# Attention values as the stationary operand in two column halves of TensorE, with the softmax sums on VectorE

**Profiler page.** One profiled execution on the slowest core, in us unless ns is written; L12 is line 12 of the kernel. 1 busy time (PEld: TensorE's weight loads), 2 busy tenths in 40 slices (PEclk: granted clock), 3 DMA queues, 4 the chain that ended last, 5 costly groups with the idle time before them and its releaser, 6 DMA issues.

```text
span 298.4 us, 6542 instructions
## 1 busy us (share of the span) xinstructions
PE 276.2 (93%) x1976; PEld 243.2 (82%) x1976; DVE 190.2 (64%) x709; ACT 165.0 (55%) x402; POOL 139.7 (47%) x231
## 2 busy tenths in 40 slices
PE   7699999999999999999886999999999999999930
PEld 7588888998888888987764898888888989988820
DVE  1648655556665677778786476667666666654566
ACT  2247887777777656655341256566565666654410
POOL 8003876666668743676760013333333333333520
PEclk9979999999999999999998699999999999999995
DMA  7279733333331110222262223333333333211886
GB/s 234 22 168 382 230 102 103 99 108 105 104 110 39 36 56 3 72 90 94 72 221 68 69 58 110 104 101 101 109 110 107 107 109 109 72 55 53 313 311 222
DMA packets 27324, 35.37 MB, mean 119 GB/s; under 512 B 8123, under 2 KB 18619, under 8 KB 27291
## 3 DMA queue, kind: packets, MB, share of 16 engines
q1 hardware_dynamic: 20688, 24.69, 26.8%
q0 software_dynamic: 3408, 9.41, 8.9%
q10 hardware_dynamic: 3195, 0.85, 1.3%
HBM read 22.07 MB, written 12.87 MB: 117 GB/s over the span
## 4 chain that ended last, share of the span: by engine, by line
PE 89%; DVE 6%; issue 2%; ACT 1%; DMA 1%; SPq 0%; POOL 0%; DVEq 0%; POOLq 0%
PE psum L952 15%; PE psum L954 14%; PE psum L953 14%; PE psum L1022 12%; PE psum L958 9%; PE psum L1011 6%; PE psum L976 6%; PE psum L1038 5%; PE psum L1005 2%; PE psum L1056 2%; PE psum L1085 1%; DVE resid L934 1%; DVE resid L930 1%; PE psum L997 1%; DMA probs<-lists 1%
## 5 line engine op out<-in xcount | busy, mean ns | idle before, releaser
L440 POOL DMA_INDIRECT results<-probs_t,place x39 | 37.4, 959 | 81.2 <-ACT probs_t L546 81.2
L766 DVE TENSOR_REDUCE row_max<-psum 128x16 f32<-128x1232 f32 x16 | 23.1, 1441 | 27.2 <-PE psum L954 27.2
L409 POOL TENSOR_TENSOR w_lo<-w_stage,w_hi 128x256 fp32r<-128x256 f32 x54 | 37.8, 729 | 5.5 <-ACT w_hi L487 5.5
L1022 PEld LDWEIGHTS psum<-vals,probs_t 128*128 128x128 f32 x320 | 38.0, 192 | 2.8 <-issue 2.7
L1022 PE MATMUL psum<-vals,probs_t 128*128 128x51 f32 x320 | 39.8, 274 | 0.0
L952 PE MATMUL psum<-w_lo,h_hi 128*128 (+1 forms) x110 | 32.0, 291 | 5.0 <-DVE h_lo L819 5.0
L531 ACT ACTIVATE act_s<-psum,share 128x256 f32<-128x256 f32 x39 | 18.5, 475 | 32.2 <-PE psum L954 32.2
L400 POOL DMA_INDIRECT lists<-rows,dest x32 | 31.7, 991 | 9.5 <-issue 7.6
L819 DVE TENSOR_TENSOR h_lo<-psum,h_hi 128x256 fp32r<-128x256 f32 x55 | 23.3, 423 | 20.0 <-ACT h_hi L462 19.9
L952 PE MATMUL psum<-w_lo,x_hi 128*128 (+1 forms) x82 | 36.0, 439 | 0.0
L954 PE MATMUL psum<-w_hi,x_hi 128*128 (+1 forms) x82 | 32.4, 395 | 0.0
(11 more groups left out here) (162 smaller groups left out, 670.9 us busy)
## 6 DMA issues: line engine op xcount, KB each, us to landing
w_stage<-in_ffn SPq DMA_DIRECT2D x27, 256.0 KB, 2.7
probs<-lists SPq DMA_DIRECT2D x39, 131.0 KB, 2.1
w_hi<-results SPq DMA_DIRECT2D x7, 512.0 KB, 7.1
out_x<-resid SPq DMA_DIRECT2D x7, 256.0 KB, 2.3
lists<-pad_rows SPq DMA_DIRECT2D x9, 131.0 KB, 2.7
x_t<-in_xt SPq DMA_DIRECT2D x1, 896.0 KB, 9.8
resid<-in_x SPq DMA_DIRECT2D x1, 896.0 KB, 10.8
x_t<-in_xt SPq DMA_DIRECT2D x1, 768.0 KB, 4.9
```

What stands on the lines that cost most here:

```text
L409: pool.tensor_tensor(w_lo[:, to], w_stage[:, of], w_hi[:, to].bitcast(F32), ALU.subtract).then_inc(s["split_lo"], 1)
L440: pool.indirect_dma_start(results, bass.IndirectOffsetOnAxis(ap=place[:, j:j + 1], axis=0), y_rows[:, cols(par)], None).then_inc(b_out[par ...
L766: dve.tensor_reduce(v3(row_max[:, :], 4)[:, :, 0:HEADS_PER_BANK], score_view, axis=AXX, op=ALU.max).then_inc(s["maxed"], 1)
L1022: last = mm(o_b[:, head_base(c) * HV:(head_base(c) + VHEADS) * HV], probs_t[:, cols(c, P)], vals[:, cols(batch * CHUNKS + c, VHEADS * HV)] ...
```

**Starting point.**

- median of three runs: 299.77 us
- profiled execution, its own time: 300.18 us
- span of the profile: 298.4 us
- TensorE busy, matmuls: 276.2 us (93%)
- TensorE weight loads: 243.2 us (82%)
- VectorE busy: 190.2 us (64%)
- ScalarE busy: 165.0 us (55%)
- GpSimd busy: 139.7 us (47%)
- value products, L1022, 320 passes: 39.8 us, 274 ns each
- TensorE's share of the chain that ended last: 89%

**Task.**

```python
x = x + xattn(layernorm(x), ctx)      # x: 2 x 1024 x 256, ctx: 2 x 77 x 256, 16 heads of 16
x = x + moe(layernorm(x))             # 8 experts, top 2, and a shared expert; hidden size 256

def xattn(query, kv):
    q, k, v = query @ w_q.T, kv @ w_k.T, kv @ w_v.T            # each split into heads of 16
    attn = softmax(einsum('bqhd,bkhd->bhqk', q, k) / 4)
    return einsum('bhqk,bkhd->bqhd', attn, v).reshape(B, T, 256) @ w_o.T
```

**Patch.** The masked values become the stationary operand, and the transposed probabilities move. Heads are taken in four windows of four (64 output columns); window `w` writes PSUM partitions 64 to 127 for odd `w` and 0 to 63 for even `w`. A chunk of keys that straddles two windows is multiplied twice, so there are 13 products in place of 10; their order alternates between the halves. The result comes out transposed. The sums of the exponentials are taken by VectorE from `probs`, in two halves; VectorE inverts them, GpSimd spreads each over its head's 16 columns, TensorE transposes the result, ScalarE copies it out, and VectorE multiplies. The values of the second batch entry are masked into the same buffer, at `i == 8`, once the first eight tiles have been read.

```diff
+WINDOWS = HEADS // VHEADS                                   # VHEADS = 4
+WINDOW_OF = tuple(P * c // KEYS // VHEADS for c in range(CHUNKS))
+STRADDLING = tuple(c for c in range(CHUNKS) if min(P * c + P - 1, HEADS * KEYS - 1) // KEYS // VHEADS > WINDOW_OF[c])
+VALUE_PAIRS = tuple((c, WINDOW_OF[c]) for c in range(CHUNKS)) + tuple((c, WINDOW_OF[c] + 1) for c in STRADDLING)
+VALUE_ORDER = (((0, 0), (2, 1), (1, 0), (3, 1), (2, 0)),
+               ((4, 2), (4, 1), (5, 2), (7, 3), (6, 2), (7, 2)),
+               ((8, 3), (9, 3)))
...
+            def inverse_widened(t):                         # GpSimd, first thing in iteration t + 1
+                pool.wait_ge(s["inv_done"], t + 1)
+                need(pool, s["spread_ps"], t)
+                pool.tensor_copy(v3(inv_e[:, :], HEADS), row_inv[:, :].unsqueeze(2)
+                                 .to_broadcast([P, HEADS, HD])).then_inc(s["inv_wide"], 1)
...
                 if live(i - 1):                             # ScalarE
-                    copied(attn_t[:, :], a_b[:, 0:DIM], "at_ps", i, "at_out")
+                    copied(inv_b[:, :], a_b[:, 0:DIM], "spread_ps", i, "spread_out")
...
-            def divided(t):                                 # VectorE
-                heads = v3(o_b[:, 0:HEADS * HV], HEADS)
-                dve.wait_ge(s["pv_ps"], t + 1)
-                dve.reciprocal(row_inv[:, :].unsqueeze(2), heads[:, :, HD:HV]).then_inc(s["inv_done"], 1)
-                dve.wait_ge(s["inv_done"], t + 1)
-                tt(v3(attn[:, :], HEADS), heads[:, :, 0:HD],
-                   row_inv[:, :].unsqueeze(2).to_broadcast([P, HEADS, HD]), ALU.mult).then_inc(s["normed"], 1)
+            def sums(t, g):
+                half = HEADS // 2
+                dve.wait_ge(s["exped"], 2 * t + g + 1)
+                need(dve, s["inv_done"], t)
+                dve.tensor_reduce(row_sum[:, cols(g, half)], v3(probs[:, cols(g, HALF_COLS)], half),
+                                  axis=AXX, op=ALU.add).then_inc(s["summed"], 1)
+
+            def inverse(t):
+                dve.wait_ge(s["summed"], 2 * t + 2)
+                need(dve, s["inv_wide"], t)
+                dve.reciprocal(row_inv[:, :], row_sum[:, :]).then_inc(s["inv_done"], 1)
+
+            def weighted(t):
+                dve.wait_ge(s["pv_ps"], t + 1)
+                dve.wait_ge(s["spread_out"], t + 1)
+                tt(attn_t[:, :], o_b[:, 0:DIM], inv_b[:, :], ALU.mult).then_inc(s["weighted"], 1)
...
-                if live(i - 1):                             # VectorE's loop, behind ranks_picked
-                    divided(i - 1)
                 if live(i + 1):
                     stats_first(i + 1)
                 g = group_ending(i - MASKS)
                 if g is not None:
                     route_masks(g)
+                sums(i, 0)
                 if live(i + 1):
                     query_low(i + 1)
                     stats_mean(i + 1)
                     stats_variance(i + 1)
+                if live(i - 1):
+                    weighted(i - 1)
+                sums(i, 1)
+                inverse(i)
+                if i == TILES_PER_BATCH:
+                    values(1)
...
-            def attended(t, lo=0, hi=CHUNKS):               # TensorE
-                for c in range(lo, hi):
-                    last = mm(o_b[:, head_base(c) * HV:(head_base(c) + VHEADS) * HV],
-                              probs_t[:, cols(c, P)], vals[:, cols(batch * CHUNKS + c, VHEADS * HV)],
-                              start=c == 0, stop=c == CHUNKS - 1, skip_group_check=True)
+            def attended(t, groups):
+                for n in groups:
+                    for c, w in VALUE_ORDER[n]:
+                        pair = VALUE_PAIRS.index((c, w))
+                        first = c == min(a for a, b in VALUE_PAIRS if b == w)
+                        last = mm(o_b[VW * (w % 2):VW * (w % 2 + 1), cols(w // 2, P)], vals[:, cols(pair, VW)],
+                                  probs_t[:, cols(c, P)], start=first, stop=False, skip_group_check=True)
...
             def projected(t):
-                pe.wait_ge(s["at_out"], t + 1)
+                pe.wait_ge(s["weighted"], t + 1)
...
-                    attended(i - 1, 0, VALUE_SPLIT)         # TensorE's loop: scores(i), this, peaks(i)
+                    attended(i - 1, (0, 1))
...
-                    attended(i - 1, VALUE_SPLIT, CHUNKS)    # behind peaks(i), before shifted(i)
+                    attended(i - 1, (2,))
...
-                    attn_transposed(i - 1)                  # behind the first four chunks' transposes
+                    inverse_spread(i - 1)
```

More of the change, by code:

```diff
@@ L30 @@
 PCOLS = CHUNKS * P
-VHEADS = 3
-VN = CHUNKS * VHEADS
+VHEADS = 4
 VW = VHEADS * HD
-HV = HD + 1
-VALUE_SPLIT = 8
+WINDOWS = HEADS // VHEADS
+WINDOW_OF = tuple(P * c // KEYS // VHEADS for c in range(CHUNKS))
+STRADDLING = tuple(c for c in range(CHUNKS) if min(P * c + P - 1, HEADS * KEYS - 1) // KEYS // VHEADS > WINDOW_OF[c])
+VALUE_PAIRS = tuple((c, WINDOW_OF[c]) for c in range(CHUNKS)) + tuple((c, WINDOW_OF[c] + 1) for c in STRADDLING)
+VN = len(VALUE_PAIRS) * VHEADS
+VALUE_ORDER = (((0, 0), (2, 1), (1, 0), (3, 1), (2, 0)),
+               ((4, 2), (4, 1), (5, 2), (7, 3), (6, 2), (7, 2)),
+               ((8, 3), (9, 3)))
 SPLIT_FROM, SPLIT_PARTS = 2, (3, 3, 3, 3, 3, 3, 3, 2, 2, 2)
@@ L82 @@
 TURNED_BANK = (0, 2, 3)
-def head_base(c):
-    return min(P * c // KEYS, HEADS - VHEADS)
 def group_ending(t):
@@ L173, in layer_kernel @@
     wq_c, wo = (sb(n, KT * DIM) for n in ("wq_c", "wo"))
-    attn_both = sb("attn_both", 2 * DIM)
-    wq, attn, attn_t = attn_both[:, :], attn_both[:, 0:DIM], attn_both[:, DIM:2 * DIM]
+    attn_t, inv_e, inv_b = (sb(n, DIM) for n in ("attn_t", "inv_e", "inv_b"))
     gate = sb("gate", KT * EXPERTS)
@@ L184, in layer_kernel @@
     k_lo = sb("k_lo", BATCH * 2 * BANK_COLS, F32R)
-    vals = sb("vals", BATCH * VN * HV)
+    vals = sb("vals", VN * HD)
     ident = sb("ident", P)
@@ L206, in layer_kernel @@
     q_hi, q_lo = sb("q_hi", DIM, F32R), sb("q_lo", DIM, F32R)
-    row_max, row_inv = sb("row_max", P), sb("row_inv", HEADS)
+    row_max, row_sum, row_inv = sb("row_max", P), sb("row_sum", HEADS), sb("row_inv", HEADS)
     peak_t, of_head = sb("peak_t", P, F32R), sb("of_head", BANK_COLS, F32R)
@@ L212, in layer_kernel @@
     probs, probs_t = sb("probs", PCOLS), sb("probs_t", PCOLS)
+    wq = probs[:, 0:KT * DIM]
     th, score, ranked, top8 = (sb(n, 4 * EXPERTS) for n in ("th", "score", "ranked", "top8"))
@@ L261, in layer_kernel @@
         "ln1_step rstd1_done q_ps q_high q_low s_ps maxed peak_ps peak_out shifted exped pt_ps pt_out "
-        "pv_ps inv_done normed at_ps at_out o_ps x1_done ln2_step rstd2_done xn2_done "
+        "pv_ps summed inv_done inv_wide spread_ps spread_out weighted o_ps x1_done ln2_step rstd2_done xn2_done "
         "t2_ps t2_out gate_ps tanh_g route_step rank_ps rank_read place_step dest_done "
@@ L364, in _ @@
                                ALU.add).then_inc(s["masked"], 1)
[L366 to L371, removed]
+            for n, (c, w) in enumerate(VALUE_PAIRS):
+                cut(val_mask[:, cols(n, VHEADS)], ALU.is_ge, 0.0, P * c - KEYS * VHEADS * w, [-KEYS, VHEADS], 1)
+            pool.wait_ge(s["masked"], 4 + len(VALUE_PAIRS))
+            for n, (c, w) in enumerate(VALUE_PAIRS):
+                cut(val_mask[:, cols(n, VHEADS)], ALU.is_ge, 0.0, KEYS * VHEADS * w + KEYS - 1 - P * c,
                     [KEYS, VHEADS], -1)
@@ L413, in _ @@
             for i in range(TILES):
+                if live(i - 1):
+                    inverse_widened(i - 1)
                 for t in SCATTERS.get(i, ()):
@@ L424, in _ @@
                     low_part(n)
+            inverse_widened(TILES - 1)
             scatter(8)
@@ L454, in _ @@
             act.dma_start(ctx_t, ctxt).then_inc(s["ctx_in"], 16)
-            act.dma_start(wq[:, :], wqt).then_inc(s["wq_in"], 16)
+            act.dma_start(wq, wqt).then_inc(s["wq_in"], 16)
             act.dma_start(wv, wvt).then_inc(s["wv_in"], 16)
@@ L475, in exponentials @@
                     act.wait_ge(s["rstd1_done"], i + 1)
+                need(act, s["summed"], 2 * i - 1 + g)
                 act.activation(v3(probs[:, cols(g, HALF_COLS)], 2),
@@ L583, in _ @@
             normed_rows(TILES - 2)
-            copied(attn_t[:, :], a_b[:, 0:DIM], "at_ps", TILES, "at_out")
+            copied(inv_b[:, :], a_b[:, 0:DIM], "spread_ps", TILES, "spread_out")
             logits(TILES - 3)
@@ L603, in values @@
                 dve.wait_ge(s[f"v_in{b}"], 32)
[L604 to L609, removed]
+                need(dve, s["pv_ps"], b * TILES_PER_BATCH)
+                to, source = v3(vals[:, :], len(VALUE_PAIRS)), v3(v_rows[b], CHUNKS)
+                heads = v3(val_mask[:, :], len(VALUE_PAIRS))
+                for a, n, first, step in ((0, CHUNKS, 0, 1),) + tuple(
+                        (CHUNKS + m, 1, c, 1) for m, c in enumerate(STRADDLING)):
```

(47 more changed lines are left out.)

**After the run.** Run time went up by 4.0%.

The changed kernel takes 311.83 us (median of 10 runs, 310.05 to 312.79) against 300.03 us (10 runs) for the kernel before: 1.0398 times the time, 95% interval 1.0363 to 1.0434. It is slower, and outside the predicted range.

A forecast was written before the change was run, and what follows sets the result against it. It took TensorE to bound every attention tile, 7.76 us without an idle stretch. Ordinary tiles nil, routing tiles 4 to 5 us more and the tail nil gave 304 us, range 298.5 to 311.

The forecast's parts named there:

- Ordinary tiles nil: Attention tiles without routing work: a gain of at most 0.2 us against 0.2 to 0.3 lost before the projection, net nil.
- Little of the gain can be had: Value products: the first sixteen passes cover the row maximum, four cover ScalarE's copy, so at most 0.2 us a tile gained.
- The halves beside each other, or 0.6 to 0.8 us more: 26 value passes a tile: about 1.6 us if column halves overlap; one by one, 0.6 to 0.8 us more than now.
- the forecast 0.9 us: Value products: time saved a tile if the two column halves run beside each other, at about 1.6 us for 26 passes.
- the serial case: Value products: the column halves run in series, 0.6 to 0.8 us more a tile, the kernel then about 311 us.
- Routing tiles, or the second batch's values, lose an estimated 0.5 us each: Roughly nine attention tiles, with less VectorE idle time (1.23 us for routing): 0.5 us lost each, 4 to 5 us in all.
- The tail nil: The stage behind the last attention tile: neither gain nor loss from the change.

**Why the prediction was wrong.**

It forecast the right direction and too small a size: 304 us, with 311 as the upper bound, against 311.83.

**The main cause.** In most tiles the projection now waits for a chain that did not exist: ScalarE copies the spread inverses, VectorE multiplies, and only then can TensorE project. Each ordinary tile went from 7.76 to 8.18 us. With that chain moved ahead in twelve tiles, and nothing else changed, an ordinary tile took 7.74 us, the attention 4.3 us less, and the kernel 308.93 us. In fourteen of the fifteen intervals (the first has no projection) 0.42 us would be an estimated 5.9 of the 10.6 us that the attention lost. The second cause is the masking of the second batch's values in tile 8: one interval grew from 7.76 to 11.45 us, and with the masking moved to tiles 3 and 4 it was 8.17. The third is VectorE's two sums, 0.79 us each: with 8 of 77 keys summed the attention took 3.0 us less, none of it in ordinary tiles and 2.2 of it in the interval of the masking.

**"Ordinary tiles nil": the step that failed.** It set a gain of 0.2 us against a loss of 0.2 to 0.3. The loss of 0.29 us ahead of the projection was sized rightly, and the transpose of the maxima did start 0.15 us earlier. Two things were left out. The first projection pass behind a wait has no weight load done ahead of it (projection to next scores 1.06 us against 0.96). And passes over 64 columns stand further from their neighbours of another shape than those over 128 did: the four value passes behind the transpose of the maxima start 0.26 us after it in place of 0.12, and the subtraction 0.20 us after the last of them. Together transpose to subtraction takes 0.84 us in place of 0.65. So 0.19 stood against the gain of 0.15, nothing was left against the loss, and an ordinary tile grew by 0.42 us where nil was forecast. The first part, the link, is shown by the run that moved it; the second is read from the traces.

**"Little of the gain can be had": right.** The value passes ahead of the transpose of the maxima took 1.83 us before. Now the last of the 22 starts 1.47 us behind the first, and the transpose 0.20 behind that, at 1.68. The row maximum, which lies beside them, would have let it start at 1.62 (it ends 1.57 behind the first pass, and where it ended late, the transpose started 0.05 behind it). With the link and the masking moved and the sums over 8 keys the ordinary tile is 7.75 us, the same as before the change: the faster value products are worth nothing there.

**"The halves beside each other, or 0.6 to 0.8 us more": they did run beside each other.** The passes of before were read as 124 ns apart; 16 in 1.83 us are 114. The 22 passes start 70 ns apart on average, (1.74 - 0.27) / 21, but in two chains side by side, and in either chain a pass starts 109 ns behind the last. The gain stayed below the forecast 0.9 us also because the split is uneven: 14 of the 22 passes lie in one half, and the four behind them all in the other. With the passes of one half set behind each other the chains still overlapped (22 passes in 1.85 us), so no run shows the serial case. The Trainium skill, page "TensorE: Matmul & The Clock Gate", section "LDWEIGHTS (loading the stationary operand)", says that a load's time goes by its columns and not by its rows, by its formula an estimated 107 ns for 128 columns and 53 for 64. The 114 ns of before agree with the first but for 7; the 109 ns within one half do not follow the second, and no run here separates the load of 64 columns from the 128 columns that move.

**"Routing tiles, or the second batch's values, lose an estimated 0.5 us each": mis-sized.** Apart from the link, tiles with routing lost 0 to 0.44 us, and the masking 3.3. The product of 640 elements and the three of 64 took 2.92 us, against 1.23 for the same four at 18 us. Beside them GpSimd was copying the inverses, in 1.00 us where it needed 0.39 in other tiles. TensorE stood idle for 1.8 us behind it, and then the passes ran at half the clock for 1.4 us of further loss (3.12 against 1.74). A page of the Trainium skill, "SBUF — State Buffer", section "SBUF: two separate sides", says that VectorE with two SBUF inputs and GpSimd lock each other out of a shared port pair; the stretched times on both sides agree (with the masking moved, two of GpSimd's splits of weights beside its first product took 1.88 us in place of 1.42), but no run here took GpSimd away.

**"The tail nil": wrong.** Behind the last tile the sums and the multiplication push the routing masks back, TensorE waits 1.57 us for them, and 1.20 instead of 0.67 for the last projection's input. Twenty value passes in 2.33 us became 26 in 1.80, and that gain went into the wait. The stage behind the last maxima grew from 169.6 to 172.0 us, although the lower clock held less of it: the granted clock was 0.57 over 8 us before (162 to 170) and over 4 us now (175 to 179). With all three causes taken away it was 0.57 over 8 us again, and the stage was 3.9 us longer than before.

**What stays open.** The three causes don't add up in the whole time: without them the kernel still took 304.3 us, 1.2% above before, though its attention was 1.3 us from that of before. The difference lies behind the attention, and the trace places most of it: 1.6 us up to the experts, around the two waits named; 0.8 us in the tiles of the experts (2.56 us each against 2.54, with unchanged code); 0.7 us where ScalarE waits for a transfer near the end; and 0.6 us in the last passes, which ran at half the clock. Why the experts' tiles are slower, and whether the waits would go with another order in that stage, no run tested.

**What to carry to other kernels.**

When work leaves the engine that bounds a stage, find what runs beside it: here VectorE's row maximum covered the value products, so that faster ones could bring 0.2 us a tile at most, and they brought nothing. Count what passes of another shape cost at their borders: here 0.19 us a tile, more than they won. A product moved behind a matrix multiplication, in exchange for one ahead of it, adds a copy and a multiplication just ahead of the next consumer; ask how early its inputs exist and issue the chain then. Work that is done once (masking a second batch's values) belongs where the engine behind it has slack, and a wait of 1 to 2 us of TensorE is to be priced with the low clock that can follow.

**What the runs showed of the hardware.**

- An idle TensorE started 0.05 us behind the end of the copy that it waited for (13.77 against 13.72). Behind value passes over 64 columns, the transpose over the whole array and the subtraction over 32 rows started 0.20 us after the last pass's start; behind those over 128 columns the transpose started 0.11 after it.
- The clock fell to 1.2 GHz also where TensorE was hardly idle. With only the sums added to the kernel before, the transpose of the maxima was late by 0.2 us, TensorE was busy 0.95 of the microsecond in which that happened, and the granted clock was 0.50 from 78 to 81 us; the interval grew by 1.66 us. In the changed kernel a wait of 1.57 us was followed by no fall.
- Fp32 passes with 64 stationary and 128 moving columns started 109 ns apart in one column half, and those of the other half 7 to 57 ns beside them, 70 ns on average over 22 passes of which 14 lie in one half. Those with 128 stationary and 51 moving columns started 114 ns apart.
- Passes of the other column half started although three passes that the program puts ahead of them had not yet (second chain 0.28 us behind the first, in the order that sets one half behind the other).
